# Feed-forward phase of an encoder-decoder kernel: loops written out, last attention's keys and values projected one batch earlier, softmax sums inverted in three blocks

## The chip, the core and the metric

The kernel runs on one core of one Trainium2 chip. The metric is the device time in microseconds (us). The core has five engines, each with its own instruction stream: TensorE (PE; its weight loads are listed as PEld), VectorE (DVE), ScalarE (ACT), GpSimd (POOL) and SyncE (SP). Here SP and POOL also start DMA transfers; both queues are served in order. The engines wait for each other by semaphores.

## The reference

An encoder layer over `ctx` (8 batches, 1444 tokens, 128 features, 16 heads), a decoder layer over `x` (8 batches, 100 tokens) that attends to the encoder's result, and a last attention in which 10 chosen tokens of a batch attend to the raw `ctx`:

```
x = src;  x = x + mha(ln(x), ln(x), enc_w, rel_bias)          # encoder, src = ctx
memory = x + relu(ln(x) @ ff1.T + b1) @ ff2.T + b2
y = tgt;  y = y + mha(ln(y), ln(y), ..., causal)               # decoder
y = y + mha(ln(y), memory, ...)                                # keys and values from memory
y = y + relu(ln(y) @ dff1.T + c1) @ dff2.T + c2
q = top10(y) @ Wq.T;  k = ctx @ Wk.T + bk;  v = ctx @ Wv.T + bv   # last attention, on raw ctx
y[top10] = softmax(q k / sqrt(8)) v @ Wo.T + bo
```

## The kernel before

Six phases follow each other: norm and projections of the encoder (until about 260 us), the encoder's attention (until 3638 us), the feed-forward phase `context_phase` (about 3640 to 4073 us), the decoder's attentions, its feed-forward part, and the last attention. Between phases no engine runs ahead: SP's stores of a phase have landed before SP issues the next phase's loads. The instructions of an engine are executed in the order in which the code emits them; nothing reorders them. `wait_ge` on a semaphore holds the engine and all that is behind it.

`context_phase` treats one batch per round, its 1444 tokens in NC = 3 chunks of 484, 484 and 476 columns (`CH`, `CW`), each tile being 128 features by the chunk's columns. Each of the five engines runs a hardware loop over the 8 batches (`hinted_loop`). The round of a batch:

- POOL loads the input chunk `x` (L902), the attention's result `att` (L904) and the inverse softmax sums `inv` (L905), multiplies `att` by `inv` (L909) and later squares the centred values (L914).
- PE projects the attention's result (`c_o_ps`, L947), takes the mean (L954), the variance (L963, into rows 0, 32 and 64 of one tile), spreads the inverse deviation over the partitions (L969, "pick"), and does the feed-forward products f1 (L976) and f2 (L980).
- ACT takes the square root (`c_sd`, L1013), scale and shift (L1019), relu (L1025); DVE adds residuals (L1046, L1062), centres (L1051), inverts the deviation (L1053) and scales (L1057).
- Two sets of keys and values are projected by the helper `keys_values` (L930 keys, L935 values) and copied out by ACT (L998, L1005): `kl`, `vl` from the raw `x` for the last attention, and `kc`, `vc` from the feed-forward result for the decoder's attention. `last_keys_values` stands on PE around the variance: chunk 0 before it, chunks 1 and 2 behind it. ACT copies in the same places, so the square root stands behind the copies of chunk 0. `kc`, `vc` come at the round's end. Each of the four has one set of buffers; one PSUM bank serves all keys and one all values.
- SP stores kl, kc, vl, vc of the batch, in this order (L880, L886).

Ahead of the loop, SP loads the softmax sums `den` (128 x 1444), DVE inverts them in one instruction (L1039), SP stores them (L871), and POOL's first load waits for that store. `done(n)`, `slot_free(n)` and `bank_free(n)` are the semaphore values at which chunk n is finished, its buffer or its bank may be overwritten.

In the first phase only PE runs a hardware loop (L234); the other engines' code is written out there or has loops of its own that the change leaves alone.

Of the kernel before, what the change touches and what calls it, by code (L numbers as in the profile page):

```python
# [65 lines left out]
def done(n):  # L66

    return n + 1 + NC
# [16 lines left out]
def norm_and_project_phase(nc, m):  # L85
# [5 lines left out]
    with ctx:  # L91
# [99 lines left out]
        def _(pe):  # L191
# [41 lines left out]
            pe.wait_ge(s_weights, 16)  # L233
            with hinted_loop(nc, pe, 0, B - 1) as b:  # L234
                norm(b + 1)
                project(b)
                spread_deviation(b + 1)
# [603 lines left out]
def context_phase(nc, m):  # L841
# [6 lines left out]
    with ctx:  # L848
        sb = lambda name, shape, dt: ctx.enter_context(nc.sbuf_tensor(name, shape, dt))
        sem = lambda name: nc.alloc_semaphore(name)  # L850
        den = sb("den", [B * H, T], fp32)
        x, att, inv, x1, xc, sq, xn, kc, kl = (sb(f"c_{n}", [128, NC, CH], fp32) for n in ("x", "att", "inv", "x1", "xc", "sq", "xn", "kc", "kl"))
        sd, pick = sb("c_sd", [SUB * NC, CH], fp32), sb("c_pick", [SUB * NC, 128], fp32)
# [3 lines left out]
        f1_ps = ctx.enter_context(nc.psum_tensor("c_f1_ps", [128, 2, 512], fp32))  # L857
        (den_in, den_done, den_out, attn, proj, x1_out, mean, centred, squared, var, dev, recip, scaled, normed, f1_mm, relu, f2_mm, mem,
         kl_mm, kl_out, kc_mm, kc_out, vl_mm, vl_out, vc_mm, vc_out, v_zero) = (sem(f"c_{n}") for n in (
             "den_in", "den_done", "den_out", "attn", "proj", "x1_out", "mean", "centred", "squared", "var", "dev", "recip", "scaled", "normed", "f1_mm", "relu", "f2_mm", "mem",  # L860
             "kl_mm", "kl_out", "kc_mm", "kc_out", "vl_mm", "vl_out", "vc_mm", "vc_out", "v_zero"))
        passed, spread, picked = sem("c_passed"), sem("c_spread"), sem("c_picked")
        loaded, x_loaded, kl_st, kc_st, vl_st, vc_st = ([sem(f"c_{n}{c}") for c in range(NC)] for n in ("loaded", "x_loaded", "kl_st", "kc_st", "vl_st", "vc_st"))
        block = ctx.enter_context(nc.Block())

        @block.sync
        def _(sp):

            sp.dma_start(den[:, :], m.d_den).then_inc(den_in, 16)
            sp.wait_ge(den_done, 1)  # L870
            sp.dma_start(m.d_inv, den[:, :]).then_inc(den_out, 16)  # L871
            for s in (kl_st, kc_st, vl_st, vc_st):
                for c in range(NC):
                    sp.sem_inc(s[c], 16)
            with hinted_loop(nc, sp, 0, B) as b:
                for store, ready, src, dst in ((kl_st, kl_out, kl, m.d_kl), (kc_st, kc_out, kc, m.d_kc)):
                    for c in range(NC):
                        n, w = b * NC + c, CW[c]
                        sp.wait_ge(ready, done(n))
                        sp.dma_start(dst[b, :, CH * c:CH * c + w], src[:, c, 0:w]).then_inc(store[c], 16)  # L880
                for store, ready, src, dst in ((vl_st, vl_out, vl, m.d_vl), (vc_st, vc_out, vc, m.d_vc)):
                    for c in range(NC):
                        n = b * NC + c
                        sp.wait_ge(ready, done(n))
                        part = src[:, c, :, :, :].rearrange("p t g x -> p t (g x)") if src is vc else src[:, c, :, :]
                        sp.dma_start(dst[b, :, 4 * c:4 * c + 4, :], part).then_inc(store[c], 16)  # L886
            for s in (kl_st, kc_st, vl_st, vc_st):
                for c in range(NC):
                    sp.wait_ge(s[c], 16 * (B + 1))

        @block.gpsimd
        def _(pool):
            for s in (attn, squared):
                pool.sem_inc(s, NC)
            pool.wait_ge(den_out, 16)
            with hinted_loop(nc, pool, 0, B) as b:
                for c in range(NC):

# [3 lines left out]
                    pool.dma_start(x[:, c, 0:w], m.inputs["ctx"][b, :, CH * c:CH * c + w]).then_inc(x_loaded[c], 16)  # L902
# [12 lines left out]

        @block.tensor
        def _(pe):
# [19 lines left out]

            with hinted_loop(nc, pe, 0, B) as b:
                def last_keys_values(chunks):

                    keys_values(b, chunks, x, "t_k", "t_v", lambda c, n: pe.wait_ge(x_loaded[c], b * 16 + 16), kl_mm, vl_mm, kl_out, vl_out)

                for c in range(NC):
                    n, w = b * NC + c, CW[c]
                    pe.wait_ge(attn, done(n))
                    pe.wait_ge(x1_out, bank_free(n))
                    nc.tensor.matmul(o_ps[:, 0:w], m.weight("e_o"), att[:, c, 0:w], start=True, stop=True).then_inc(proj, 1)  # L947
                for c in range(NC):
# [5 lines left out]
                    nc.tensor.matmul(mean_ps[:, 0:w], m.mean_w[:, :], x1[:, c, 0:w], start=True, stop=True).then_inc(mean, 1)  # L954
                pe.wait_ge(kc_out, slot_free(b * NC + NC - 1))
                pe.wait_ge(vc_out, slot_free(b * NC + NC - 1))
                last_keys_values([0])
                for c in range(NC):
# [4 lines left out]
                    nc.tensor.matmul(var_ps[SUB * c:SUB * c + SUB, 0:CH], m.mean_w[:, 0:SUB], sq[:, c, 0:CH], start=True, stop=True).then_inc(var, 1)  # L963
                last_keys_values([1, 2])
                pe.wait_ge(recip, b + 2)
# [5 lines left out]
                for c in range(NC):  # L971
# [9 lines left out]
                    last.then_inc(f2_mm, 1)  # L981
                pe.wait_ge(kl_out, done(b * NC + NC - 1))
                pe.wait_ge(vl_out, done(b * NC + NC - 1))
                keys_values(b, range(NC), x1, "c_k", "c_v", lambda c, n: pe.wait_ge(mem, done(n)), kc_mm, vc_mm, kc_out, vc_out)

        @block.scalar
        def _(act):
# [5 lines left out]
            def keys_values(b, chunks, k, v, k_name, k_mm, v_mm, k_out, v_out, k_st, v_st):  # L993
                for c in chunks:
                    n, w = b * NC + c, CW[c]
# [12 lines left out]
            act.wait_ge(v_zero, 2)  # L1008
            with hinted_loop(nc, act, 0, B) as b:
                keys_values(b, [0], kl, vl, "t_bk", kl_mm, vl_mm, kl_out, vl_out, kl_st, vl_st)  # L1010
# [3 lines left out]
                keys_values(b, [1, 2], kl, vl, "t_bk", kl_mm, vl_mm, kl_out, vl_out, kl_st, vl_st)  # L1014
                for c in range(NC):
# [13 lines left out]
        def _(dve):  # L1029
# [8 lines left out]
            dve.wait_ge(den_in, 16)  # L1038
            nc.vector.reciprocal(den[:, :], den[:, :]).then_inc(den_done, 1)  # L1039
            with hinted_loop(nc, dve, 0, B) as b:  # L1040
                for c in range(NC):
                    n, w = b * NC + c, CW[c]
                    dve.wait_ge(proj, done(n))
                    dve.wait_ge(x_loaded[c], b * 16 + 16)
                    dve.wait_ge(vc_mm, slot_free(n))
                    nc.vector.scalar_tensor_tensor(out=x1[:, c, 0:w], in0=o_ps[:, 0:w], scalar=m.column("e_bo"), in1=x[:, c, 0:w], op0=ALU.add, op1=ALU.add).then_inc(x1_out, 1)  # L1046
                for c in range(NC):
# [1140 lines left out]
```

## Time and profile before

| | |
|---|---|
| median of 3 runs (lowest, highest) | 4908.56 us (4901.74, 4912.13) |
| the profiled execution | 4894.44 us |
| its span, first to last instruction | 4892.8 us |
| busy: PE, DVE, ACT, POOL | 89%, 72%, 62%, 28% |
| mean granted TensorE clock | 0.934 |
| feed-forward phase: first load to last store landed | 3640.7 to about 4073.7 us |

The granted clock is the share of TensorE's full speed: 1.00 is 2.4 GHz and 0.50 is 1.2 GHz; a mean between them is a mixture of the two. The timeline's rows give start, duration, engine, line, operation, tiles and shapes, and in brackets the engine's idle time before it and what ended that.

### The profile page before, as it was taken

Reading aid. Unit: us, or ns where it says so; the run is one execution under the profiler, and the core shown is the slowest. Engines: PE = TensorE matmul, PEld = TensorE weight load, DVE = VectorE, ACT = ScalarE, POOL = GpSimd, SP = SyncE. Lnnn points to the kernel's source line nnn. Section 1 sums busy time; section 2 is a strip of 40 time slices with the busy share of each in tenths; the row PEclk is TensorE's granted clock in tenths of the full one; section 3 lists DMA queues with packets and bytes.
Section 4 is the critical chain, followed back from the end, with each engine's and each line's share of the span. In section 5 each row is a group of like instructions: output and inputs, shape, how many; then the busy total and the mean of one; then the engine's idle time right before and its main releaser. Section 6 shows DMA issues by size and latency. Waiting matters only on the chain. (4 is left out here: it accounts for less than half of the span.)

```text
span 4892.8 us, 187135 instructions
## 1 busy us (share of the span) xinstructions
PE 4356.9 (89%) x70882; PEld 2370.5 (48%) x70882; DVE 3544.1 (72%) x7484; ACT 3036.7 (62%) x5455; POOL 1352.8 (28%) x2290
## 2 busy tenths in 40 slices
PE   5669999999999999999999999999978886799968
PEld 1225555555555555555555555555533434534436
DVE  6668888888888888888888888888852224577522
ACT  2337777777777777777777777777764342134422
POOL 5643232332323323233232322323212222300000
PEclk7769999999999999999999999999989997689978
DMA  4631111111111111111111111111113232201012
GB/s 138 160 80 46 41 40 49 37 44 46 41 45 39 46 44 37 49 38 42 43 44 40 40 49 35 45 44 40 35 41 109 86 110 65 56 14 39 21 40 65
DMA packets 204001, 259.91 MB, mean 53 GB/s; under 512 B 121003, under 2 KB 162011, under 8 KB 203090
## 3 DMA queue, kind: packets, MB, share of 16 engines
q0 software_dynamic: 91136, 145.97, 11.7%
q1 hardware_dynamic: 112082, 102.51, 7.8%
q8 instruction: 612, 10.03, 0.8%
q14 instruction: 171, 1.40, 0.1%
HBM read 183.82 MB, written 61.86 MB: 50 GB/s over the span
## 5 line engine op out<-in xcount | busy, mean ns | idle before, releaser
L679 DVE CUSTOM_DVE_ANT_0 a_ps<-a_ps,strip 121x722 f32<-121x722 f32 (+1 forms) x3072 | 2747.1, 931 | 484.9 <-PE a_ps L730 369.2
L819 ACT ACTIVATE probs<-b_ps 121x482 f32<-121x482 f32 (+3 forms) x4608 | 2477.6, 571 | 806.7 <-PE b_ps L748 480.9
L745 PE MATMUL b_ps<-queries,keys 111*32 111x482 bf16 (+3 forms) x18432 | 1830.9, 371 | 136.9 <-issue 96.1
L730 PE MATMUL a_ps<-keys,queries 108*32 108x361 bf16 (+1 forms) x24576 | 1568.7, 324 | 56.2 <-DMA v_in<-d_v 30.5
L759 PE MATMUL o_ps<-probs,values 121*32 121x361 f32 x12288 | 1241.6, 470 | 0.4 <-ACT probs L819 0.4
L730 PEld LDWEIGHTS a_ps<-keys,queries 108*32 108x32 bf16 (+1 forms) x24576 | 593.4, 97 | 642.9 <-DVE tops L679 361.8
L745 PEld LDWEIGHTS b_ps<-queries,keys 111*32 111x32 bf16 (+1 forms) x18432 | 560.4, 97 | 618.8 <-ACT probs L819 273.4
L748 PE MATMUL b_ps<-band,ident 96*32 96x284 bf16 (+40 forms) x8704 | 659.3, 248 | 0.0
L562 POOL DMA_DIRECT2D queries<-d_qp x384 | 223.7, 582 | 1336.7 <-PEq L789 1304.6
L759 PEld LDWEIGHTS o_ps<-probs,values 121*32 121x32 f32 x12288 | 384.8, 112 | 172.4 <-issue 1.8
L679 DVE DVE_READ_ACCUMULATOR2_ANT tops<- 121x1 f32 (+1 forms) x3072 | 432.0, 141 | 0.0
L748 PEld LDWEIGHTS b_ps<-band,ident 96*32 96x32 bf16 (+1 forms) x8704 | 294.1, 97 | 176.4 <-issue 112.3
L1644 ACT ACTIVATE x_probs<-x_s_ps 121x800 f32<-121x800 f32 x192 | 160.8, 838 | 236.6 <-PE x_s_ps L1587 236.6
L1542 PE MATMUL x_m_ps<-x_keys,x_qs 32*100 32x481 f32 (+1 forms) x768 | 261.7, 674 | 2.9 <-POOL x_qs L1518 2.0
L578 POOL CAST pieces<-shift 121x12 bf16<-121x12 f32 x128 | 24.8, 194 | 824.4 <-DVE shift L686 824.4
L563 POOL DMA_DIRECT2D keys<-d_kp x384 | 219.9, 573 | 39.0 <-issue 25.1
L1668 DVE TENSOR_REDUCE x_tops<-x_m_ps 100x1 f32<-100x481 f32 x256 | 156.4, 653 | 61.5 <-PE x_m_ps L1542 61.3
L553 POOL TENSOR_SCALAR strip<-strip,edges 121x1331 f32<-121x1331 f32 (+1 forms) x64 | 189.5, 2961 | 17.3 <-POOL strip L553 9.6
L1584 PE MATMUL x_s_ps<-x_qs,x_keys 32*121 32x400 f32 (+1 forms) x768 | 181.1, 548 | 0.0
L1062 DVE SCALAR_TENSOR_TENSOR c_x<-c_f_ps,vec,c_x 128x484 f32<-128x484 f32 (+1 forms) x24 | 17.3, 719 | 161.5 <-PE c_f_ps L980 161.5
L1025 ACT ACTIVATE hid<-c_f_ps,vec 128x484 f32<-128x484 f32 (+1 forms) x96 | 63.5, 661 | 80.2 <-PE c_f_ps L976 74.7
L976 PE MATMUL c_f_ps<-c_xn,w 128*128 128x484 f32 (+1 forms) x192 | 97.7, 647 | 14.4 <-DVE c_xc L1057 14.4
(263 smaller groups left out, 3234.2 us busy)
## 6 DMA issues: line engine op xcount, KB each, us to landing
band<-d_band POOLq DMA_DIRECT2D x128, 213.0 KB, 3.0
queries<-d_qp POOLq DMA_DIRECT2D x384, 67.7 KB, 2.7
keys<-d_kp POOLq DMA_DIRECT2D x384, 67.7 KB, 2.8
strip<-in_line POOLq DMA_DIRECT2D x48, 328.0 KB, 3.8
keys<-d_step POOLq DMA_DIRECT2D x128, 101.5 KB, 3.2
d_att<-result SPq DMA_DIRECT2D x512, 11.3 KB
d_vc<-c_vc SPq DMA_DIRECT2D x24, 257.1 KB
x_vals<-d_vc SPq DMA_DIRECT2D x8, 771.4 KB
```

Source lines behind the costliest of these rows:

```text
L553: nc.gpsimd.tensor_scalar(part, part, edges[p:w, side:side + 1], None, ALU.subtract).then_inc(strip_ready[i], 1)
L562: pool.dma_start(queries[j][24 * s:24 * s + 24, 0:T], src).then_inc(loaded[j], 16)
L563: pool.dma_start(keys[j][24 * s:24 * s + 24, :], m.d_kp[b, :, bass.ds(first, HD), :]).then_inc(loaded[j], 16)
L679: nc.vector.tensor_tensor_reduce(out=block_ps, in0=block_ps, in1=strip[i][0:rows, x0:x0 + HALF].rearrange("p (c x) -> p c x", c=2), scale= ...
L730: last = nc.tensor.matmul(a_ps[p:p + w, 2 * half + c, 0:KC], queries[j][0:A_ROWS, KT * t + p:KT * t + p + w], keys[j][0:A_ROWS, HALF * hal ...
L745: last = nc.tensor.matmul(b_ps[p:p + w, c, 0:QL[c]], keys[j][0:ROWS, KT * t + p:KT * t + p + w], queries[j][0:ROWS, QS[c]:QS[c] + QL[c]], ...
L748: last = nc.tensor.matmul(b_ps[p:p + w, c, a - QS[c]:z - QS[c]], ident3[:, 0:w], band[j][:, i, w0:w0 + z - a], start=False, stop=True, ski ...
L759: last = nc.tensor.matmul(o_ps[32 * q:32 * q + 32, 0:QC], values[j][0:rows, t, :], probs[0:rows, t % 2, QC * q:QC * q + QC], start=(t == 0 ...
L819: nc.scalar.activation(probs[0:rows, t % 2, QS[c]:QS[c] + QL[c]], b_ps[0:rows, c, 0:QL[c]], ACT.Exp).then_inc(exp_out, 1)
L1542: nc.tensor.matmul(m_ps[0:Q, bank, 0:w], qs[v % XSLOTS][32 * g:32 * g + 32, k, :], keys[v % XSLOTS][32 * g:32 * g + 32, lo:lo + w], start= ...
L1584: nc.tensor.matmul(s_ps[0:rows, g, 0:GHEADS * Q], keys[j][32 * g:32 * g + 32, KT * t:KT * t + rows], qs[j][32 * g:32 * g + 32, :, :].rearr ...
L1644: nc.scalar.activation(probs[n % 2][0:rows, 2 * i:2 * i + 2, :], s_ps[0:rows, 2 * i:2 * i + 2, 0:GHEADS * Q], ACT.Exp).then_inc(exp_out, 1)
```

## The change

It touches two phases.

In the first phase PE's loop is written out (a Python `for` over constants instead of the hardware loop). In `context_phase` all five loops are written out; the input `x` gets two buffers (`xs`); the last attention's keys and values of batch 0 are projected ahead of the first round, and in round b those of batch b + 1, in the places in which those of batch b stood (none in the last round); the softmax sums are inverted, stored and waited for in three blocks of columns; POOL issues the loads of `att` and `inv` of a round first, then the `x` loads of the next batch, then the multiplications; SP stores kl and vl of batch b + 1 before kc and vc of batch b. Waits that compared with a register now compare with constants. The kernel's work is otherwise the same.

```diff
@@ norm_and_project_phase, PE
-            with hinted_loop(nc, pe, 0, B - 1) as b:
+            for b in range(B - 1):
@@ context_phase, SP
             sp.dma_start(den[:, :], m.d_den).then_inc(den_in, 16)
-            sp.wait_ge(den_done, 1)
-            sp.dma_start(m.d_inv, den[:, :]).then_inc(den_out, 16)
...
+            for c in range(NC):
+                sp.wait_ge(den_done, c + 1)
+                sp.dma_start(m.d_inv[:, CH * c:CH * c + CW[c]], den[:, CH * c:CH * c + CW[c]]).then_inc(den_out[c], 16)
...
+            store_keys(0, kl_st, kl_out, kl, m.d_kl)
+            store_values(0, vl_st, vl_out, vl, m.d_vl)
+            for b in range(B):
+                if b + 1 < B:
+                    store_keys(b + 1, kl_st, kl_out, kl, m.d_kl)
+                    store_values(b + 1, vl_st, vl_out, vl, m.d_vl)
+                store_keys(b, kc_st, kc_out, kc, m.d_kc)
+                store_values(b, vc_st, vc_out, vc, m.d_vc)
@@ POOL
-            pool.wait_ge(den_out, 16)
-            with hinted_loop(nc, pool, 0, B) as b:
+            load_x(0)
+            for b in range(B):
                 for c in range(NC):
                     n, w = b * NC + c, CW[c]
-                    pool.wait_ge(x1_out, slot_free(n))
-                    wait_alone(pool, vl_mm, slot_free(n), passed)
-                    pool.dma_start(x[:, c, 0:w], ...).then_inc(x_loaded[c], 16)
-                    wait_alone(pool, proj, slot_free(n), passed)
+                    pool.wait_ge(proj, slot_free(n))
                     pool.dma_start(att[:, c, 0:w], ...).then_inc(loaded[c], 16)
+                    if b == 0:
+                        pool.wait_ge(den_out[c], 16)
                     pool.dma_start(inv[:, c, 0:w], ...).then_inc(loaded[c], 16)
+                if b + 1 < B:
+                    load_x(b + 1)
@@ PE
-            with hinted_loop(nc, pe, 0, B) as b:
+            last_keys_values(0, range(NC))
+            for b in range(B):
...
-                pe.wait_ge(kc_out, slot_free(b * NC + NC - 1))
-                pe.wait_ge(vc_out, slot_free(b * NC + NC - 1))
-                last_keys_values([0])
+                if b:
+                    pe.wait_ge(kc_out, slot_free(b * NC + NC - 1))
+                    pe.wait_ge(vc_out, slot_free(b * NC + NC - 1))
+                else:
+                    pe.wait_ge(kl_out, done(NC - 1))
+                    pe.wait_ge(vl_out, done(NC - 1))
+                last_keys_values(b + 1, [0])
@@ ACT
-            with hinted_loop(nc, act, 0, B) as b:
-                keys_values(b, [0], kl, vl, "t_bk", ...)
+            keys_values(0, range(NC), kl, vl, "t_bk", ...)
+            for b in range(B):
+                keys_values(b + 1, [0], kl, vl, "t_bk", ...)
                 act.wait_ge(var, done(b * NC + NC - 1))
@@ DVE
-            nc.vector.reciprocal(den[:, :], den[:, :]).then_inc(den_done, 1)
-            with hinted_loop(nc, dve, 0, B) as b:
+            for c in range(NC):
+                part = den[:, CH * c:CH * c + CW[c]]
+                nc.vector.reciprocal(part, part).then_inc(den_done, 1)
+            for b in range(B):
```

ACT before, from the loop's start (L1009, run 8 times) to the copy of chunk 1; L998 and L1005 copy keys and values, L1013 is the square root, and an ACT_TABLE_LOAD, which the compiler sets, loads the table of a group of functions:

```order
L1009 BRANCH_PREFETCH_HINT
L1009 ISA
L997 ISA
L998 ACT_TABLE_LOAD
L998 ACTIVATE c_kl<-c_k_ps,vec 128x484
L1005 ACTIVATE c_vl<-c_v_ps 121x512
L1011 REGISTER_ALU
L1012 REGISTER_ALU
L1013 ACT_TABLE_LOAD
L1013 ACTIVATE c_sd<-c_var_ps,eps 96x484
L996 REGISTER_ALU
L998 ACTIVATE c_kl<-c_k_ps,vec 128x484
```

ACT now, at the same place of the second round (L1031 and L1038 copy, L1047 is the square root):

```order
L1031 ACTIVATE c_kl<-c_k_ps,vec 128x484
L1038 ACTIVATE c_vl<-c_v_ps 121x512
L1047 ACTIVATE c_sd<-c_var_ps,eps 96x484
L1031 ACTIVATE c_kl<-c_k_ps,vec 128x484
L1038 ACTIVATE c_vl<-c_v_ps 121x512
```

Of the two table loads in each of the 8 rounds one is left in the whole phase, ahead of the first round's square root.

POOL before, the first round from its first load to its multiplications (rows that only set registers are kept):

```order
L902 ISA
L902 DMA c_x<-in_ctx 128x484
L904 ISA
L904 DMA c_att<-d_att 128x1x484
L905 ISA
L905 DMA c_inv<-d_inv 128x1x484
...
L902 DMA c_x<-in_ctx 128x476
L904 ISA
L904 DMA c_att<-d_att 128x1x476
L905 ISA
L905 DMA c_inv<-d_inv 128x1x476
L908 ISA
L909 TENSOR_TENSOR c_att<-c_att,c_inv 128x484 x2
```

POOL now, the first round; the first two rows load batch 0's input, the L918 rows after the last `c_inv` batch 1's:

```order
L918 DMA c_in<-in_ctx 128x484 x2
L918 DMA c_in<-in_ctx 128x476
L926 DMA c_att<-d_att 128x1x484
L929 DMA c_inv<-d_inv 128x1x484
L926 DMA c_att<-d_att 128x1x484
L929 DMA c_inv<-d_inv 128x1x484
L926 DMA c_att<-d_att 128x1x476
L929 DMA c_inv<-d_inv 128x1x476
L918 DMA c_in<-in_ctx 128x484 x2
L918 DMA c_in<-in_ctx 128x476
L935 TENSOR_TENSOR c_att<-c_att,c_inv 128x484 x2
```

The loads of batch 0's input stand ahead of every wait for the sums now; three issues for batch 1 have come between the last `c_inv` load and the first multiplication.

## Rows read from the trace of the kernel before

**Rows 1.** stretches: us; PE, PEld, DVE, ACT, POOL busy (count); clock; DMA share; GB/s
```profile
3684.77:4031.10 346.33, 292.80 (x927) 140.50 (x925) 78.67 (x91) 144.49 (x225) 78.58 (x103) 0.94 0.34 106
3831.48:3882.81 51.33, 43.87 (x135) 20.94 (x134) 11.24 (x13) 20.65 (x32) 11.52 (x16) 0.90 0.32 102
```

**Rows 2.** timeline (start us, us, engine, line) of PE: a batch's end, two starts
```profile
3766.39 1.04 PE L935 MATMUL c_v_ps<-w,c_x 128*121 128x128 f32 x8
...
3767.26 0.98 PE L947 MATMUL c_o_ps<-c_att,w 128*128 128x484 f32 x2
...
3814.23 0.98 PE L947 MATMUL c_o_ps<-c_att,w 128*128 128x484 f32 x2
```

**Rows 3.** timeline of the third batch, from ACT's first table load to f1
```profile
3777.91 1.28 ACT L998 ACT_TABLE_LOAD   x1 [9.79 <-PE c_k_ps L930]
...
3778.61 1.18 PE L963 MATMUL c_var_ps<-c_sq,mean_w 128*32 128x484 f32 x6
...
3779.76 0.59 ACT L1005 ACTIVATE c_vl<-c_v_ps 121x512 f32<-121x512 f32 x1
...
3780.37 1.28 ACT L1013 ACT_TABLE_LOAD   x1
...
3781.66 0.66 ACT L1013 ACTIVATE c_sd<-c_var_ps,eps 96x484 f32<-96x484 f32 x1
...
3782.36 3.17 DVE L1053 RECIPROCAL c_sd<-c_sd 96x484 f32<-96x484 f32 x1 [4.68 <-ACT c_sd L1013]
...
3783.89 1.04 PE L935 MATMUL c_v_ps<-w,c_x 128*121 128x128 f32 x8
...
3785.77 0.68 PE L969 MATMUL c_f_ps<-c_sd,c_pick 32*128 32x484 f32 x2 [0.84 <-DVE c_sd L1053]
...
3788.65 3.72 PE L976 MATMUL c_f_ps<-c_xn,w 128*128 128x484 f32 x8 [1.80 <-DVE c_xc L1057]
```

**Rows 4.** groups over the phase: count, busy us, mean ns, idle before
```profile
L1013 ACT ACT_TABLE_LOAD x8 | 10.3, 1283 | 0.1
```

**Rows 5.** timeline of the phase's start
```profile
3644.70 9.18 DVE L1039 RECIPROCAL den<-den 128x1444 f32<-128x1444 f32 x1 [0.54 <-DMA den<-d_den]
3653.91 0.35 SPq L871 DMA_DIRECT2D d_inv<-den  x1
3658.20 0.59 POOL L902 DMA_DIRECT2D c_x<-in_ctx  x1 [48.91 <-issue]
...
3659.53 0.53 POOL L905 DMA_DIRECT2D c_inv<-d_inv  x1
...
3664.24 1.22 POOL L909 TENSOR_TENSOR c_att<-c_att,c_inv 128x484 f32<-128x484 f32 x1
...
3665.59 1.98 PE L947 MATMUL c_o_ps<-c_att,w 128*128 128x484 f32 x2 [29.67 <-POOL c_att L909]
```

**Rows 6.** DMA issues at the phase's end, one store of keys
```profile
d_kc<-c_kc SPq DMA_DIRECT2D x2, 242.0 KB, 2.0
```

**Rows 7.** timeline of the phase's end on SP
```profile
4064.18 1.34 SPq L886 DMA_DIRECT2D d_vl<-c_vl  x3
4065.75 3.17 SPq L886 DMA_DIRECT2D d_vc<-c_vc  x3
4073.77 0.85 SPq L1160 DMA_DIRECT2D y<-in_tgt  x2
```

**Rows 8.** timeline of PE in the fourth batch, at the lower clock
```profile
3825.80 1.82 PE L930 MATMUL c_k_ps<-c_x,w 128*128 128x484 f32 x2
...
3838.47 5.24 PE L976 MATMUL c_f_ps<-c_xn,w 128*128 128x484 f32 x8 [1.80 <-DVE c_xc L1057]
```

**Rows 9.** the page: the attention's largest PE group, and the instruction queue
```profile
L745 PE MATMUL b_ps<-queries,keys 111*32 111x482 bf16 (+3 forms) x18432 | 1830.9, 371 | 136.9 <-issue 96.1
...
q8 instruction: 612, 10.03, 0.8%
```

**Rows 10.** timeline of PE in the first phase
```profile
211.53 1.98 PE L200 MATMUL mean_ps<-x,mean_w 128*128 128x484 f32 x2 [6.20 <-DVE xc L339]
```

More of the change, by code:

```diff
@@ L851, in context_phase @@
         den = sb("den", [B * H, T], fp32)
-        x, att, inv, x1, xc, sq, xn, kc, kl = (sb(f"c_{n}", [128, NC, CH], fp32) for n in ("x", "att", "inv", "x1", "xc", "sq", "xn", "kc", "kl"))
+        xs = [sb(f"c_in{i}", [128, NC, CH], fp32) for i in range(2)]
+        att, inv, x1, xc, sq, xn, kc, kl = (sb(f"c_{n}", [128, NC, CH], fp32) for n in ("att", "inv", "x1", "xc", "sq", "xn", "kc", "kl"))
         sd, pick = sb("c_sd", [SUB * NC, CH], fp32), sb("c_pick", [SUB * NC, 128], fp32)
@@ L857, in context_phase @@
         f1_ps = ctx.enter_context(nc.psum_tensor("c_f1_ps", [128, 2, 512], fp32))
-        (den_in, den_done, den_out, attn, proj, x1_out, mean, centred, squared, var, dev, recip, scaled, normed, f1_mm, relu, f2_mm, mem,
+        (den_in, den_done, attn, proj, x1_out, mean, centred, squared, var, dev, recip, scaled, normed, f1_mm, relu, f2_mm, mem,
          kl_mm, kl_out, kc_mm, kc_out, vl_mm, vl_out, vc_mm, vc_out, v_zero) = (sem(f"c_{n}") for n in (
-             "den_in", "den_done", "den_out", "attn", "proj", "x1_out", "mean", "centred", "squared", "var", "dev", "recip", "scaled", "normed", "f1_mm", "relu", "f2_mm", "mem",
+             "den_in", "den_done", "attn", "proj", "x1_out", "mean", "centred", "squared", "var", "dev", "recip", "scaled", "normed", "f1_mm", "relu", "f2_mm", "mem",
              "kl_mm", "kl_out", "kc_mm", "kc_out", "vl_mm", "vl_out", "vc_mm", "vc_out", "v_zero"))
         passed, spread, picked = sem("c_passed"), sem("c_spread"), sem("c_picked")
-        loaded, x_loaded, kl_st, kc_st, vl_st, vc_st = ([sem(f"c_{n}{c}") for c in range(NC)] for n in ("loaded", "x_loaded", "kl_st", "kc_st", "vl_st", "vc_st"))
+        den_out, loaded, kl_st, kc_st, vl_st, vc_st = ([sem(f"c_{n}{c}") for c in range(NC)] for n in ("den_out", "loaded", "kl_st", "kc_st", "vl_st", "vc_st"))
+        x_loaded = [[sem(f"c_x_loaded{i}{c}") for c in range(NC)] for i in range(2)]
         block = ctx.enter_context(nc.Block())
@@ L874, in _, with store_keys, store_values @@
                     sp.sem_inc(s[c], 16)
[L875 to L886, printed above, removed]
+            for c in range(NC):
+                sp.wait_ge(den_done, c + 1)
+                sp.dma_start(m.d_inv[:, CH * c:CH * c + CW[c]], den[:, CH * c:CH * c + CW[c]]).then_inc(den_out[c], 16)
+            def store_keys(b, store, ready, src, dst):
+                for c in range(NC):
+                    n, w = b * NC + c, CW[c]
+                    sp.wait_ge(ready, done(n))
+                    sp.dma_start(dst[b, :, CH * c:CH * c + w], src[:, c, 0:w]).then_inc(store[c], 16)
+            def store_values(b, store, ready, src, dst):
+                for c in range(NC):
+                    n = b * NC + c
+                    sp.wait_ge(ready, done(n))
+                    part = src[:, c, :, :, :].rearrange("p t g x -> p t (g x)") if src is vc else src[:, c, :, :]
+                    sp.dma_start(dst[b, :, 4 * c:4 * c + 4, :], part).then_inc(store[c], 16)
+            store_keys(0, kl_st, kl_out, kl, m.d_kl)
[6 more added lines that the diff above has]
+                store_values(b, vc_st, vc_out, vc, m.d_vc)
             for s in (kl_st, kc_st, vl_st, vc_st):
@@ L981, in _ @@
                     last.then_inc(f2_mm, 1)
-                pe.wait_ge(kl_out, done(b * NC + NC - 1))
-                pe.wait_ge(vl_out, done(b * NC + NC - 1))
+                after = min(b + 1, B - 1) * NC + NC - 1
+                pe.wait_ge(kl_out, done(after))
+                pe.wait_ge(vl_out, done(after))
                 keys_values(b, range(NC), x1, "c_k", "c_v", lambda c, n: pe.wait_ge(mem, done(n)), kc_mm, vc_mm, kc_out, vc_out)
@@ L993, in keys_values @@
             def keys_values(b, chunks, k, v, k_name, k_mm, v_mm, k_out, v_out, k_st, v_st):
-                for c in chunks:
+                for c in chunks if b < B else ():
                     n, w = b * NC + c, CW[c]
@@ L1038, in _ @@
             dve.wait_ge(den_in, 16)
-            nc.vector.reciprocal(den[:, :], den[:, :]).then_inc(den_done, 1)
-            with hinted_loop(nc, dve, 0, B) as b:
+            for c in range(NC):
+                part = den[:, CH * c:CH * c + CW[c]]
+                nc.vector.reciprocal(part, part).then_inc(den_done, 1)
+            for b in range(B):
                 for c in range(NC):
@@ L1043, in _ @@
                     dve.wait_ge(proj, done(n))
-                    dve.wait_ge(x_loaded[c], b * 16 + 16)
+                    dve.wait_ge(x_loaded[b % 2][c], b // 2 * 16 + 16)
                     dve.wait_ge(vc_mm, slot_free(n))
-                    nc.vector.scalar_tensor_tensor(out=x1[:, c, 0:w], in0=o_ps[:, 0:w], scalar=m.column("e_bo"), in1=x[:, c, 0:w], op0=ALU.add, op1=ALU.add).then_inc(x1_out, 1)
+                    nc.vector.scalar_tensor_tensor(out=x1[:, c, 0:w], in0=o_ps[:, 0:w], scalar=m.column("e_bo"), in1=xs[b % 2][:, c, 0:w], op0=ALU.add, op1=ALU.add).then_inc(x1_out, 1)
                 for c in range(NC):
```

20 lines of the change are left out of this document (14 added, 6 removed).

## The prediction

> **What bounds the kernel now.** The changed code lies in the feed-forward phase, 9% of the span, and in PE's loop of the first phase. I first summed a stretch of whole batches, from one square root to the same one seven batches later: 346.33 us, 49.5 us a batch, with PE busy 292.80 of them at a granted clock of 0.94 [rows 1]. So PE is the fullest engine, but not full. Next the timeline of one batch. The third batch runs at full clock throughout and takes 3814.23 − 3767.26 = 46.97 us from one `c_o_ps` product to the next [rows 2]. The reader is to look for the place at which PE has nothing to do: between variance and f1. There the chain is [rows 3]: the variance ends on PE at 3778.61 + 1.18 = 3779.79; the square root starts only at 3781.66, 1.87 us later; then the reciprocal on DVE (3.17), the pick on PE at 3785.77, f1 at 3788.65. What fills the 1.87 us stands on ACT: a table load that begins at 3777.91 and pushes the two copies of chunk 0 back to 3780.35, and behind them a second table load, 1.28 us, that ends at the square root. There are 8 of the second kind at 1283 ns each [rows 4], and the code shows one of the first kind in each round too. So in this stretch ACT's loads end last, not the arithmetic.
>
> At the phase's start a chain of another kind runs: inversion of the sums (9.18 us), store, wait of POOL, three loads a chunk, multiplication, first product at 3665.59 [rows 5]. At its end SP's stores hold the next phase: first load of `y` at 4073.77, 8.0 us after the first `vc` store was issued [rows 7].
>
> **Table loads.** The written-out ACT stream keeps one load, ahead of the first square root; the hardware loop needed two per round. This follows from the instruction order, so it isn't in doubt; its worth is. Without the first load the copies of chunk 0 run when their products are there: the load now starts at 3777.91, so the key copy would start there; the value product precedes the variance on PE, done by about 3778.7, and its copy (0.59) would end by about 3779.5, before the variance does. The square root would then start about 0.1 us after the variance, at 3779.89 instead of 3781.66: 1.77 us. One load alone is the lower end, 1.28 us [rows 4]. In the batches whose variance runs at the lower clock there is less to save, so I take 1.65. What is late next? On PE, chunks 1 and 2 of the keys and values stand between variance and pick. Chunk 2 now ends at 3783.89 + 1.04 = 3784.93, and the pick waits for the reciprocal until 3785.77 [rows 3]. Earlier by 1.77 the pick could start at 3784.00. The key product of chunk 1 no longer waits for a late copy, and the copies behind the square root come 1.1 us earlier or more, so I estimate chunk 2's end at 3783.7: just in time. Seven rounds give 7 × 1.65 = 11.6 us, between 9.0 and 12.4. In the first round the one load is left where it stands now, directly ahead of the square root: 0.3 us.
>
> **The start.** The inversion begins at 3644.70. Three blocks cost about 9.5 us (the 484-column reciprocal takes 3.17 [rows 3]), so the last ends 0.3 us later than the one instruction does, and the x loads that now run beside the load of the sums may delay all by some 0.5: 3654.7. The first two blocks are hidden: they are stored and loaded while the third is inverted. The third's store: 242 KB landed in 2.0 us at the phase's end [rows 6], the whole store released POOL after 3658.20 − 3653.91 = 4.29 us [rows 5]; I take 2.2, since the block is of the small store's size. POOL then issues the last `inv` load (0.53) and the three x loads of batch 1, which stand ahead of the multiplications: 3 × 0.65 = 2.0 us with their gaps, estimated from the 0.59 of one [rows 5]. Then one multiplication (1.22) and 0.13 to PE. The first product comes at 3654.7 + 2.2 + 0.5 + 2.0 + 1.4 = 3660.8, a gain of 4.8 us. The ends: 1.6 (a store that takes the whole store's time and a delay of 1.5) and 5.3 (no delay). The new work, keys and values of batch 0, lies on PE and ACT in this wait: three chunks at the lower clock are at most 3 × (1.82 + 2 × 1.04) = 11.7 us [rows 3, 8], from about 3645 to 3657, four before they would matter.
>
> **The end.** The three `vl` stores no longer stand between kc and vc of the last batch. Their issue is 1.57 us (4064.18 to 4065.75 [rows 7]); that is the lower end. If the tail is bound by bandwidth, the vl stores (121 x 512 elements each, against 121 x 544 of vc) are nearly half of the bytes, and so of the 9.6 us from 4064.18 to 4073.77 [rows 7]: 4.6 us. I take 3.0, the middle.
>
> **What costs or gives nothing.** PE's branch back: the next `c_o_ps` begins at 3767.26 while the last value product is still in flight until 3767.43 [rows 2], so no stall of the loop is left to remove. The second x buffer: x was loaded in the round before its use already, and no row of the steady rounds waits for it. `vl` ahead of `kc` on SP: its last product ends at 3784.93 [rows 3], kc's come at the end of the round, near 3814 [rows 2], so nothing behind it waits. In the last round the keys and values are gone from PE, but they filled waits; the chain is the same. In the first phase PE's first mean product after the branch is followed by 6.20 us of waiting for DVE [rows 10]; if that cover were gone, the branch could give some tenths of a us, seven times. I count zero.
>
> **Sum.** 11.6 + 0.3 + 4.8 + 3.0 = 19.7 us; by the ends between 9.0 + 0 + 1.6 + 1.6 = 12.2 and 12.4 + 0.3 + 5.3 + 4.6 = 22.6. The profiled execution took 4894.44 us, its span 4892.8; it would fall to about 4874.7. The median of the timed runs lies 14 us higher, at 4908.56; I take that difference to lie in what the change leaves alone, so I forecast 4908.6 − 19.7 = 4888.9 us. With the runs' own spread (5 us to either side) its own range is 4881 to 4901.
>
> **Rivals.** B, the clock comes back. A full-clock batch takes 46.97 and the mean is 49.48: 2.5 us a batch, 17.5 in seven, go to stretches at 1.2 GHz, as f1's 5.24 against 3.72 us in the fourth and third batch [rows 3, 8]. The low stretches follow the waits around the variance, and these shrink by 1.65. Against it: the other waits of a round, between the single-bank `c_o_ps` and mean products, stay. All of it given back: 4908.6 − 19.7 − 17.5 = 4871.4. The Trainium skill ("TensorE: Matmul & The Clock Gate", HAM oscillation — how this bites in real kernels) says that waits which come back in every round drop the array's clock in every round. By that rule, the trace agrees in part: the same wait ahead of f1 was followed by a drop in the fourth batch and by none in the third. Shorter waits would mean fewer drops, with B's time as the end.
>
> C, PE takes ACT's place. The margin between chunk 2 and the pick is only 0.3 us. If PE runs chunks 1 and 2 at the lower clock, where a key product pair takes 1.82 instead of 1.05 us [rows 8], they end past 3785.77 and the table loads' 11.6 us are lost. Against it: in the third batch this stretch ran at full clock (1.04 [rows 3]). Left are start and end: 4908.6 − 7.8 = 4900.8, within 0.2%.
>
 If each stalled PE for the 4.29 us that a store needs to release POOL, that is 43 us, and the kernel is 23 us slower: 4932. It decides the sign from 2 us a transfer, and from (19.7 + 9.8) / 10 = 2.9 us a slowing that can be seen. Against it: in the attention, which also runs through such transfers, the waits charged to issue ahead of its largest group are 96.1 us [rows 9], 0.16 a transfer even if all were fetches; that makes 1.6 us here. The Trainium skill ("Runtime: NRT & Kernel Launch", Instruction fetch mechanics) says that crossing a block of code is mostly hidden while a taken branch out of the fetched window stalls. By its first half D costs nothing, as the attention's rows say; by its second the loop would have paid at each branch, which rows 2 do not show.
>
> **Chances.** The forecast 0.68, B 0.14, C 0.13, D 0.05. No change is what lies within 0.2%, 9.8 us, about what a measurement of this kernel can tell. Of the forecast 0.66 are measured as faster and 0.02 as no change; B is faster; of C 0.02 are faster and 0.11 the same; of D 0.04 slower and 0.01 the same. That makes faster 0.82, same 0.14, slower 0.04. The range from 4872 to 4902 holds the forecast, most of B and most of C.
>
> **What would show it.** One table load in the phase; square root within 0.3 us of the variance from the second round on; pick 1.5 to 1.8 us earlier after the variance, with PE waiting for DVE and not the reverse (C otherwise); first `c_o_ps` about 20 us after the load of the sums is issued instead of 25; `y` loaded some 3 us sooner after the last copy. Seven rounds from root to root should take about 335 us; near 317 it is B. Waits of PE charged to issue that recur every 230 records would be D. A phase as long as before, or an attention that got longer, makes the prediction wrong.

## The result, and the profile after

| | before | after |
|---|---|---|
| median of 4 runs (lowest, highest) | 4909.08 us (4901.74, 4912.13) | 4751.77 us (4748.74, 4754.99) |
| ratio, 95% interval | | 0.9682 [0.9665, 0.9699] |
| span of the profiled execution | 4892.8 us | 4749.6 us |
| attention, from the first store of the sums to the last | 3281.6 us | 3179.9 us |
| feed-forward, from the load of the sums to the first product on `y` | 438.1 us | 406.1 us |
| all behind that | 814.0 us | 804.9 us |

The forecast was 4888.9 us; the kernel is 157 us faster, not 19.7. The two profiled executions are 143.2 us apart, since the one before was 14.6 us shorter than its median. Of these 143.2 us 101.7 lie in the attention, whose code is the same line for line. The feed-forward phase gives 32.0. The 9.1 us behind it stay open: the same code takes 802 to 814 us in the kernels below, whatever was changed ahead of it.

**Feed-forward phase after.** The stretch that answers to [rows 1], seven rounds from root to root (us; PE, PEld, DVE, ACT, POOL busy; clock; DMA share; GB/s):

```profile
3577.59:3898.55 320.96, 281.92 (x913) 134.71 (x911) 78.66 (x91) 126.97 (x209) 74.74 (x97) 0.97 0.34 111
```

It is 25.4 us shorter, at a higher clock. A round at full clock, from the timeline as in [rows 3]:

```profile
3664.91 0.66 ACT L1031 ACTIVATE c_kl<-c_k_ps,vec 128x484 f32<-128x484 f32 x1 [9.45 <-PE c_k_ps L956]
...
3665.67 1.18 PE L995 MATMUL c_var_ps<-c_sq,mean_w 128*32 128x484 f32 x6
3665.78 0.60 ACT L1038 ACTIVATE c_vl<-c_v_ps 121x512 f32<-121x512 f32 x1 [0.21 <-PE c_v_ps L961]
...
3666.89 0.66 ACT L1047 ACTIVATE c_sd<-c_var_ps,eps 96x484 f32<-96x484 f32 x1 [0.52 <-PE c_var_ps L995]
3667.59 3.17 DVE L1089 RECIPROCAL c_sd<-c_sd 96x484 f32<-96x484 f32 x1 [2.84 <-ACT c_sd L1047]
...
3669.59 1.04 PE L961 MATMUL c_v_ps<-w,c_in 128*121 128x128 f32 x8
...
3670.82 0.67 PE L1001 MATMUL c_f_ps<-c_sd,c_pick 32*128 32x484 f32 x2 [0.19 <-DVE c_sd L1089]
```

No table load is left in the chain: the variance ends at 3666.85 and the root starts 0.04 us later, where it was 1.87. The last value product ends at 3670.63, 0.19 us before the pick, which waits for DVE: the margin on which rival C rested is thin and held. The start and the end, as in [rows 5] and [rows 7]:

```profile
3542.66 9.20 DVE L1075 RECIPROCAL den<-den 128x484 f32<-128x484 f32 x3 [0.57 <-DMA den<-d_den]
...
3554.16 0.52 POOL L929 DMA_DIRECT2D c_inv<-d_inv  x1 [0.26 <-DMA d_inv<-den]
3554.67 1.65 POOL L918 DMA_DIRECT2D c_in<-in_ctx  x3
3556.30 2.40 POOL L935 TENSOR_TENSOR c_att<-c_att,c_inv 128x484 f32<-128x484 f32 x2
3557.60 1.98 PE L975 MATMUL c_o_ps<-c_att,w 128*128 128x484 f32 x2 [6.31 <-POOL c_att L935]
...
3933.66 1.64 SPq L892 DMA_DIRECT2D d_vc<-c_vc  x3
3940.45 0.84 SPq L1196 DMA_DIRECT2D y<-in_tgt  x2
```

The first product stands 19.0 us behind the load of the sums (24.9 before). `y` is loaded 6.3 us after the last copy, 9.2 before.

**Attention.** The branch on PE that closes the attention's loop, line L797 (durations in ns: lowest, median, highest; first and last start). Before:

```profile
L797 PEldq COMPARE_BRANCH  x31: 88/3545/3918, 450.0 to 3569.1; - x31
```

After:

```profile
L797 PEldq COMPARE_BRANCH  x31: 88/1392/1755, 450.4 to 3462.5; - x31
```

The branch that closes a pass of four units took 3.5 us and takes 1.4 (the last of the 31 leaves the loop in 88 ns). PE's timeline at one branch, before:

```profile
965.58 0.80 PE L759 MATMUL o_ps<-probs,values 121*32 121x361 f32 x8
969.44 0.39 PE L745 MATMUL b_ps<-queries,keys 111*32 111x482 bf16 x4 [3.06 <-issue]
```

And after:

```profile
951.82 0.80 PE L759 MATMUL o_ps<-probs,values 121*32 121x361 f32 x8
953.53 0.39 PE L745 MATMUL b_ps<-queries,keys 111*32 111x482 bf16 x4 [0.91 <-ACT probs L819]
```

PE's waits of the attention, before (us in total, times, longest):

```profile
PE b_ps L745 <- issue: 96.1, 43, 3.4
```

After:

```profile
PE b_ps L745 <- ACT probs L819: 21.7, 31, 1.3
...
PE b_ps L745 <- issue: 4.3, 13, 0.5
...
PE o_ps L759 <- issue: 1.9, 1, 1.9
```

So the 96.1 us of [rows 9] are no even tax on 612 transfers but one stop of some 3 us in each pass.

The stop has a second price, the clock. Four microseconds right behind a branch, with the columns of [rows 1]; before, the branch ended at 1279.1 us:

```profile
1280.00:1284.00 4.00, 3.72 (x44) 1.89 (x40) 1.95 (x4) 2.07 (x4) 1.16 (x2) 0.50 0.00 0
```

After, it ended at 1254.2 us:

```profile
1255.00:1259.00 4.00, 3.72 (x76) 2.15 (x70) 2.79 (x7) 3.34 (x7) 3.64 (x2) 1.00 0.03 5
```

The granted clock is 0.50 (1.2 GHz) there before and 1.00 (2.4 GHz) after, and PE does 44 products instead of 76. Before, such a fall follows 21 of the 30 branches taken, 92 us at 0.50 in all; after, it follows none.

From one branch to the next the instruction queue brings 18 transfers in each pass before and 17 after. The page after has 19 transfers fewer, although more code is written out:

```profile
q8 instruction: 593, 9.72, 0.9%
```

### The profile page after: what moved, and what is told of

It is laid out like the page before. It is cut to its first block and busy times, and to the rows that moved or that the text cites. A ratio compares the mean times of both kernels' runs of the same rounds, so it can differ in the third digit from the quotient of the medians.

```text
span 4749.6 us, 186179 instructions
## 1 busy us (share of the span) xinstructions
PE 4313.1 (91%) x70882; PEld 2343.0 (49%) x70882; DVE 3543.7 (75%) x7486; ACT 3013.6 (63%) x5440; POOL 1347.6 (28%) x2290
## 5 line engine op out<-in xcount | busy, mean ns | idle before, releaser
L745 PE MATMUL b_ps<-queries,keys 111*32 111x482 bf16 (+3 forms) x18432 | 1808.5, 368 | 65.3 <-PE o_ps L759 39.1
L730 PE MATMUL a_ps<-keys,queries 108*32 108x361 bf16 (+1 forms) x24576 | 1551.2, 322 | 57.8 <-DMA v_in<-d_v 30.0
L759 PE MATMUL o_ps<-probs,values 121*32 121x361 f32 x12288 | 1227.3, 467 | 2.3 <-issue 1.9
L730 PEld LDWEIGHTS a_ps<-keys,queries 108*32 108x32 bf16 (+1 forms) x24576 | 582.5, 96 | 655.2 <-DVE tops L679 384.9
L745 PEld LDWEIGHTS b_ps<-queries,keys 111*32 111x32 bf16 (+1 forms) x18432 | 548.8, 96 | 523.6 <-ACT probs L819 306.9
L200 PE MATMUL mean_ps<-x,mean_w 128*128 128x484 f32 (+1 forms) x48 | 41.4, 961 | 75.6 <-DVE xc L339 67.1
```

The lines of the kernel that those rows point to most:

```text
L730: last = nc.tensor.matmul(a_ps[p:p + w, 2 * half + c, 0:KC], queries[j][0:A_ROWS, KT * t + p:KT * t + p + w], keys[j][0:A_ROWS, HALF * hal ...
L745: last = nc.tensor.matmul(b_ps[p:p + w, c, 0:QL[c]], keys[j][0:ROWS, KT * t + p:KT * t + p + w], queries[j][0:ROWS, QS[c]:QS[c] + QL[c]], ...
L759: last = nc.tensor.matmul(o_ps[32 * q:32 * q + 32, 0:QC], values[j][0:rows, t, :], probs[0:rows, t % 2, QC * q:QC * q + QC], start=(t == 0 ...
```

## The experiments

All are variants of one of the two kernels. "Increments" are instructions on PE that add to a semaphore nobody waits for, put where PE waits 30 us for the attention's first values, ahead of the stretch that is compared (with 173 the first store of the sums comes 3 us later, with 248 it comes 15 later; the column of the attention leaves that out, the column of all contains it):

```diff
+            pad = nc.alloc_semaphore("a_pad")
+            for _ in range(173):
+                pe.sem_inc(pad, 1)
             pe.wait_ge(constants_in, 16 * (2 * SLOTS + 1))
```

What was measured, in order of where the loop starts (the start is worked out below; the branch is the median, the transfers are the instruction queue's; the last column is from several chips, on which the kernel before took 4877 to 4909 us). The rows with 32, 64, 128, 168, 212 and 248 increments and the one without the hint are single executions:

| kernel | start in its block | attention us | branch us | transfers | all us |
|---|---|---|---|---|---|
| changed + 248 | 6 | 3175.0 | 1.58 | 594 | 4763.8 |
| changed | 14 | 3179.9 | 1.39 | 593 | 4751.8 |
| changed + 32 | 46 | 3168.9 | 1.31 | 593 | 4742.2 |
| changed + 64 | 78 | 3155.0 | 0.45 | 593 | 4726.6 |
| changed + 83 | 97 | 3271.4 | 3.48 | 622 | 4844.7 |
| changed + 128 | 142 | 3275.2 | 3.56 | 622 | 4846.5 |
| changed + 168 | 182 | 3295.3 | 3.29 | 624 | 4867.4 |
| changed + 212 | 226 | 3374.6 | 3.20 | 624 | 4961.0 |
| changed, no hint | 14 | 3286.1 | 3.66 | 622 | 4856.9 |
| changed, no loop | | 3117.7 | | 552 | 4689.1 |
| changed, first phase in its loop | 97 | 3286.9 | 3.55 | 619 | 4850.3 |
| before | 97 | 3281.6 | 3.55 | 612 | 4909.1 |
| before + 173 | 14 | 3170.3 | 1.25 | 583 | 4783.8 |
| before, first phase written out | 14 | 3173.5 | 1.40 | 585 | 4782.8 |
| before, attention written out | | 3116.5 | | 541 | 4724.8 |

**Which part, and is it the place?** Four kernels: the first phase's edit alone,

```diff
-            with hinted_loop(nc, pe, 0, B - 1) as b:
+            for b in range(B - 1):
```

the feed-forward edit alone (the same lines the other way in the changed kernel), the kernel before with 173 increments, and the changed one with 83.

> The kernel before with one edit of the change: PE's loop of the first phase written out; the feed-forward phase is as before. From the first store of the sums to the last the attention took 3281.5 us before and 3179.8 us after, with the same code; PE's loop of the attention closes 31 times, with a branch of 3.5 us in the middle of its range before and 1.4 us after. Theory A (place of the loop): PE's instruction stream is fetched in blocks, and the written-out first phase moves the start and the end of the attention's loop to another place in them, on which the price of its branch depends. A expects branches of about 1.4 us, an attention of about 3180 us and 4800 to 4810 us in all. Theory B (the loop itself): a first loop with a hint leaves the later one worse off, wherever it stands; B expects the same here. Theory C (the feed-forward edit slows or speeds the attention by way of the memory layout or of code behind the loop): branches of 3.5 us and 4909 us.

> The changed kernel with PE's loop of the first phase put back, so only the edit of the feed-forward phase is left. A and B: branches of the attention's loop as before, 3.5 us, attention about 3281 us, feed-forward from the load of the sums to the first product on y about 406 us as in the changed kernel (438 before), in all 4860 to 4875 us. C: attention 3180 us, in all 4750 to 4760 us.

> The kernel before, all loops kept, with 173 semaphore increments put on PE's stream behind the first phase, where PE waits 30 us for the first values of the attention. Counted from the instructions, the written-out first phase puts 685 more ahead of the attention's loop, which is 2 blocks of 256 (16 KB at 64 bytes each) and 173. A: the loop stands in its blocks as in the changed kernel, so branches of about 1.4 us, attention about 3180 us, in all 4800 to 4810 us. B and C: 3.5 us, 3281 us and 4909 us.

> The changed kernel with 83 such increments at the same place: 173 + 83 = 256, so the loop stands in its blocks as in the kernel before. A: branches of about 3.5 us, attention about 3281 us, in all 4850 to 4860 us. B and C: 1.4 us, 3180 us and 4752 us.

Measured beside a kernel before of 4877.39 us on that chip: 0.9805 [0.9776, 0.9835], 0.9936 [0.9913, 0.9958], 0.9810 [0.9780, 0.9839] and 0.9928 [0.9901, 0.9954]. Their absolute times lie under the expected ones, as the kernel before lies 32 us under its time on the first chip; so the ratios count. The attention and the branch come out as theory A of these expectations has them in all four. The branch in the second (3554 ns) and the third (its line is L800, since the increments add three lines ahead of it):

```profile
L797 PEldq COMPARE_BRANCH  x31: 88/3554/3962, 449.5 to 3574.7; - x31
```

```profile
L800 PEldq COMPARE_BRANCH  x31: 88/1245/1715, 452.9 to 3458.2; - x31
```

173 instructions that do nothing, in time that PE has to spare, buy as much as the written-out first phase; 83 in the changed kernel lose it again. Theories B and C of these expectations (not the prediction's rivals of that name) have fallen: it is the place. The feed-forward edit alone is worth 0.64% (0.42 to 0.87), 31 us of 4909.

**What in the place decides?** Other counts of increments.

> The changed kernel with 32 increments ahead of the attention's loop on PE. In the trace of the changed kernel the last transfer of the instruction queue starts 0.7 to 1.2 us before the branch and the branch ends 1.4 us after that transfer lands; in the kernel before a transfer starts 0.9 us after the branch and the branch again ends 1.4 us after it lands. Theory A1 (the branch waits for the block that holds its target; it is brought ahead only where the branch stands in the right part of its own block): a branch 32 instructions further on has its target brought 0.8 us earlier, so about 0.6 us a branch and an attention of about 3150 us, unless the edge of the right part lies within these 32, when it is 3.5 us and 3270 to 3285. Theory A2 (the price rises evenly from 1.4 us here to 3.5 at 83): 2.2 us and about 3220 us.

> 128 increments, half a block. A1: past 83 the target is still not brought ahead, 3.5 us and 3270 to 3285 us in the attention. A2: over the top and falling again, about 2.9 us, 3250 us.

> 168 increments. A1: either still 3.5 us, or the right part has begun again and its early end has the largest lead: 0.1 to 0.3 us, the price of a branch whose target is there, and an attention of about 3135 us. A2: 2.3 us, about 3225 us.

> 212 increments, which is 44 before the place of the changed kernel. A1: the target is asked for about 1 us later than in the changed kernel, so 2.4 us and about 3220 us, or, if it isn't asked for before the branch at all, 3.5 us and 3275. A2: 1.6 us, about 3190 us.

Neither A1's lead of 0.8 us (32 gave 1.31 us) nor A2's straight line came out; 128 did what A1 said, 168 nearly, and 212 was worse than any forecast: its attention had 218 us at the lower clock (93 in the kernel before), and PE stopped twice in a pass. Its timeline at one branch:

```profile
997.47 0.39 PE L748 MATMUL b_ps<-queries,keys 111*32 111x482 bf16 x4 [2.63 <-issue]
997.67 0.29 PE L751 MATMUL b_ps<-band,ident 96*32 96x158 bf16 x4
997.75 0.49 PE L733 MATMUL a_ps<-keys,queries 108*32 108x361 bf16 x6
1000.61 0.48 PE L733 MATMUL a_ps<-keys,queries 108*32 108x361 bf16 x2 [2.37 <-issue]
```

PE stops at the branch and again some 30 instructions on; with 168 the second stop, of some 1.4 us, comes 75 on. There the loop's second block begins. A transfer is 16 KB, 256 instructions by the 173 + 83 that close the circle, so the loop starts 226 and 181 instructions into a block there, and at about 14 without increments. By the trace it has 2000 weight loads, 2000 products and 263 others, 4263 or 16 blocks and 167: started at 89 or less it touches 17 blocks, else 18. Theory A3, that 17 or 18 blocks decide, was tested on both sides, between 46 and 97 and between 226 and 14:

> The changed kernel with 64 increments ahead of the attention's loop on PE. In the kernels with 168 and 212 increments PE stops a second time, 75 and 30 instructions behind the start of the loop: there the loop's second block begins, so its start stands 181 and 226 instructions into a block of 256, and without increments 13 or 14. The loop has 4263 instructions, 16 blocks and 167; it touches 17 blocks where its start stands at 89 or less, which is up to 75 increments, and 18 behind that. Theory A3 (17 blocks: the target is brought ahead; 18: it isn't): 64 increments, start at 78: 1.4 us a branch, attention 3165 to 3180 us, 593 transfers of the instruction queue. Rival (the edge lies elsewhere between 32 and 83, by another rule): 3.5 us, 3270 to 3285 us, 622 transfers.

> 248 increments, 8 before the place of the changed kernel. A3: start at 5 or 6, 17 blocks, 1.4 us, attention 3165 to 3185 us. Rival (what is good reaches evenly to both sides, and falls off toward the bad place at 212): 2 to 3 us, 3220 to 3330 us.

Both came out on the side of A3, 593 and 594 transfers. The edges are bracketed by that (78 to 97, and 226 to 6), not met. 64 did better than A3 had it, with the cheapest branch of all:

```profile
L800 PEldq COMPARE_BRANCH  x31: 88/448/755, 451.2 to 3440.1; - x31
```

**Is it the hint, and what is a stream without a branch worth?** The loop without its hint, and the loop written out, in the changed kernel and in the one before:

```diff
-            with hinted_loop(nc, pe, 0, (NU - 4) // SLOTS) as it:
+            for it in range((NU - 4) // SLOTS):
```

> The changed kernel with the hint of PE's loop in the attention left out (one instruction fewer ahead of the loop's end). If the hint is what has the target brought ahead in the changed kernel: branches of 3.5 us or more, attention 3270 us or more. If the hint does nothing and the place alone decides: 1.4 us and 3180 us.

> The changed kernel with PE's loop of the attention written out too, so that it has no branch left. With 0, 32, 83, 128, 168 and 212 increments ahead of the loop the attention took 3179.9, 3168.9, 3271.4, 3275.2, 3295.3 and 3374.6 us, and the instruction queue 593 transfers where the branch took 1.4 us, 622 to 624 where it took 3.5. Theory A (the branch waits for the block of its target): a stream without a branch needs the same number of blocks in order, each asked for ahead, as in the middle of the loop now. From the kernels with 83 and 0 increments, 2.15 us of branch were worth 3.4 us a pass; 1.44 us of branch are then worth 1.4 to 2.3 us a pass, 43 to 70 us in all: attention 3110 to 3137 us, in all 4682 to 4710 us if the rest stands as in the changed kernel. Rival: code that is run once is fetched from a colder place, and each block costs PE a wait: at 0.2 us for each of 560 blocks 112 us more, in all above 4800 us; or another engine's loop is the bound once PE is faster: no change, 4750 us.

> The kernel before with one edit: PE's loop of the attention written out; the first phase and the feed-forward phase keep their loops. If the branch is all that the place of the loop decided: attention about 3118 us as in the changed kernel without a branch, feed-forward 435 to 440 us, in all 4909 - 164 = 4745 us by the first chip's time, a ratio of 0.965 to 0.969. If the place of the code ahead matters beside the branch: attention of 3150 us or more.

Without the hint the branch costs 3.66 us at the good place too, and a pass has 18 transfers, although the loop touches 17 blocks there: the hint brings the target ahead, but only where the loop touches 17 blocks. The Trainium skill ("Runtime: NRT & Kernel Launch", Instruction fetch mechanics) says that a taken branch out of the fetched window waits for a transfer, and that prefetch is purely sequential. The first the runs show: in the kernel before a transfer starts some 1.0 us behind the branch, which ends 1.4 us after it has landed. The second they do not, since with the hint a branch was over in 0.45 us. Written out, the attention takes 3117.7 us in the changed kernel and 3116.5 in the one before, as forecast, and the 516 blocks of that code (31 x 4263 / 256) show no wait for code: 0.9580 [0.9546, 0.9614] for the first, which beats both kernels, and 0.9660 [0.9639, 0.9681] for the second, one line's edit with the gain of the whole change.

**How much are the table loads?** A 1x1 exponential on ACT behind the key product of chunk 0 in seven rounds, and the same with a 1x1 copy ahead of it (the diff is that of the second kernel):

```diff
+                if b + 1 < B:
+                    act.wait_ge(kl_mm, done((b + 1) * NC))
+                    nc.scalar.activation(spare[:, 0:1], m.eps[0:1, 0:1], ACT.Copy)
+                    nc.scalar.activation(spare[:, 1:2], m.eps[0:1, 0:1], ACT.Exp)
                 keys_values(b + 1, [0], kl, vl, "t_bk", ...)
```

> The changed kernel with a 1x1 exponential on ACT in the first seven rounds of the feed-forward phase, placed behind the key product of the next batch's chunk 0, so that each of these rounds has two table loads again where the kernel before had them (and 0.2 us for the exponential). A round at full clock takes 44.6 us in the changed kernel and 47.0 in the kernel before. If the table loads make up that difference: 47.0 to 47.3 us a round at full clock, seven rounds 330 to 345 us against 315 to 324 without. If the forecast's 1.65 us is their worth and the rest comes from elsewhere (POOL's loads that no longer stand ahead of the multiplications, the missing branch): 46.2 to 46.5 us. In all 4765 to 4775 us.

> As the kernel with one exponential per round, but with a 1x1 copy ahead of it on ACT, which holds the first of the two table loads until the key product of chunk 0 is there, as in the kernel before; without it that load ran in idle time and seven rounds took 330.6 us, against 315 to 324 in the kernels with no load in them. The two small instructions are 0.4 us. If the two loads are what the change took from a round: 46.9 to 47.5 us a round at full clock and 335 to 350 us for seven. If the first load costs nothing here: as with one, 330 us.

In the first the load ran ahead of the wait, in idle time, so one load is late there. Seven rounds took 330.6 and 333.3 us; the median of the kernels without is 318.0. The timeline of the second:

```profile
3760.22 0.20 ACT L1047 ACTIVATE c_spare<-eps 1x1 f32<-1x1 f32 x1 [9.45 <-PE c_k_ps L957]
3760.42 1.28 ACT L1048 ACT_TABLE_LOAD   x1
3760.98 1.18 PE L996 MATMUL c_var_ps<-c_sq,mean_w 128*32 128x484 f32 x6
...
3762.96 1.28 ACT L1052 ACT_TABLE_LOAD   x1
3764.25 0.66 ACT L1052 ACTIVATE c_sd<-c_var_ps,eps 96x484 f32<-96x484 f32 x1
```

The chain of [rows 3] is back, the root 2.09 us behind the variance. A round at full clock takes 46.69 us, just under the 46.9 expected, and 2.05 more than the 44.64 of the changed kernel. Some 0.3 of that are the small instructions: from the first of them to the root 4.03 us pass, and 3.75 from the first load to the root in [rows 3]. So the two loads are about 1.8 of the 2.33 us between 46.97 and 44.64. Six of the seven stretches from root to root hold loads here, hence 333 and not 335 to 350. In all the two kernels took 4755.8 us (4765 to 4775 expected) and 4764.3 us, one execution each.

## Why the prediction was wrong

**The step that failed** is "PE's loop of the first phase", in the part on what costs or gives nothing. It asked only what that loop's own branch costs (a branch there takes 0.23 us in the trace) and counted zero. The attention's 101.7 us came from what it did not ask: 685 more instructions ahead of the attention's loop, which closes with a branch of 3.5 us, taken 30 times. From the first branch to the last a pass took 3.6 us less, 107 us in 30 passes. The branch itself is 2.2 of the 3.6 (3.6 and 1.4 us in the mean), 66 us.

Most of the rest is the clock. In the kernel before, a pass without its branch took 99.1 us in the 9 passes whose clock stayed at 1.00 and 100.9 in the mean of the 21 with a stretch at 0.50, which makes 39 us in all; in the changed kernel it takes 98.8 with the clock at 1.00. That a stop of PE costs clock as well was the prediction's rival B, which it looked for in the feed-forward phase alone. Some 5 of the 107 us are lost again where the loop is left: there the changed kernel stops for 1.9 us (the last row of the waits after), its clock falls behind that, and from the last branch to the last store it takes 73.3 us instead of 68.8.

**The misreading that hid it** stands under rival D: "96.1 us, 0.16 a transfer even if all were fetches". The sum was divided by the queue's 612 transfers. The view of the waits gives the count, 43, and the longest, 3.4 us; of an even tax none would be that long. D had the right resource and the wrong sign and place: it was already being paid, and is the first row of PE's waits over the whole kernel.

**Table loads**, 11.6 us: the mechanism held, and the size nearly: 1.83 us a round at the root (1.65 forecast), and about 1.8 in the kernel that has the loads back, which is 12.6 us in seven rounds. But a round at full clock gained 2.33 us, 16.3 in seven. The sum had nothing for the other 0.5: the pick waited 0.24 us behind the reciprocal and now 0.06, and f1 follows the pick 0.2 us sooner. With both loads back these two stayed gained (0.05 us, and 2.70 instead of 2.88), so they come from another part of the edit; which one is open.

**Rival B** came half true beside it. Above seven rounds at full clock lay 346.3 - 7 x 46.97 = 17.5 us before and 321.0 - 7 x 44.64 = 8.5 after: 9.0 of B's 17.5 us of clock came back. Four rounds now run at 44.6 us, three still take 47.4 or 47.5. That is one execution of each; the seven rounds took 340.2 to 346.3 us in the four kernels with the looped code and 315.3 to 323.9 in the eleven with the new code and no added loads.

**Start**, 4.8 us: 5.9. **First round**, 0.3 us: from the first product to the first root it lost 0.8. **End**, 3.0 us: 2.9 from the last copy to `y`, of which 2.1 are lost again, since the last round's own end, from root to last copy, takes 35.5 us instead of 33.4; the prediction had counted that part as unchanged. Alone, the feed-forward edit's 31 us lie between the sum, 19.7, and B's 37.2.

## What to carry to other kernels

A loop whose code is fetched again in each pass (17 or 18 transfers here) can have a price at its branch, and an edit ahead of it, in another phase too, can raise or lower that; here by up to 220 us (3155.0 to 3374.6) with the same work, of which a part is clock that falls behind the stop. So look for the branch's duration on the line of the loop, divide a wait's sum by its own count and look at its longest, and before a gain far from the edit is credited to the edit, move the loop by dummy instructions. Here the loop written out was the fastest; with the loop kept, it was the places in which it touches the fewest blocks.

## What was not expected of the hardware

- The hint on the loop works or does not by place: 0.45 to 1.58 us where the body touches 17 blocks of 256 instructions, 3.2 to 3.6 us where it touches 18. Why it fails with 18, and why 64 increments give 0.45 us where 32 give 1.31, is open. In the changed kernel the transfer before the branch starts 0.7 to 1.2 us ahead of it and the branch ends 1.4 us after it lands.
- A start near a block's end (226 of 256) costs twice: 2.63 us at the branch and 2.37 us again some 30 instructions later.
- A stop of some 3 us at a branch was followed by the lower clock in 21 of 30 passes; stops of 1.4 us never were (0 of 30).
- 516 blocks of code that runs once cost PE no wait that the view puts down to issue. In the changed kernel with the attention written out, the page has for the group of [rows 9]:

```profile
L745 PE MATMUL b_ps<-queries,keys 111*32 111x482 bf16 (+3 forms) x18432 | 1781.8, 368 | 25.2 <-PE o_ps L759 23.8
```
